# First attention of a gated two-layer block: the causal mask as marker rows and 32-column bands, and the second maxima in another place

## The chip, the cores and the metric

The kernel runs as one program on the 8 cores of one Trainium2 chip. Every core computes the first attention for all 32 sequences, because the feed-forward part behind it needs a maximum over the whole batch; only the last stages are divided, four sequences to a core. The metric is device microseconds (us) of the slowest core. The engines are TensorE (PE, its weight loads PEld), VectorE (DVE), ScalarE (ACT), GpSimd (POOL) and SyncE (SP), which here only issues transfers. Each engine works through its own queue in program order and waits at semaphores for the others.

## The reference, cut to what matters

The change touches only the first attention: 32 sequences of 100 queries, 16 heads of 16, and 100 keys, since the causal mask leaves out the other 261 of the 361.

```python
def _L0_xattn_ref(q, k, v, Wq, bq, Wk, bk, Wv, bv, Wo, bo, mask, causal):
    qh = (q @ Wq.T + bq).reshape(Bq, Tq, H, DK).transpose(0, 2, 1, 3)
    kh = (k @ Wk.T + bk).reshape(Bq, Tk, H, DK).transpose(0, 2, 1, 3)
    vh = (v @ Wv.T + bv).reshape(Bq, Tk, H, DK).transpose(0, 2, 1, 3)
    logits = jnp.einsum('bhqd,bhkd->bhqk', qh, kh) / jnp.sqrt(jnp.float32(DK))
    if causal:
        causal_mask = jnp.tril(jnp.ones((Tq, Tk), dtype=jnp.bool_))
        logits = jnp.where(causal_mask[None, None, :, :], logits, neg_inf)
    if mask is not None:
        logits = jnp.where(mask[:, None, None, :] != 0, logits, neg_inf)
    alphas = jax.nn.softmax(logits, axis=-1)
    context = jnp.einsum('bhqk,bhkd->bhqd', alphas, vh)
    return context @ Wo.T + bo

x = x + jnp.tanh(g_xattn[0]) * _L0_xattn_ref(_layernorm(x, axis=-1), ctx_1024, ctx_1024, ...)
```

Behind it stand a feed-forward part with quantised activations, a second cross attention with position bias, and a last projection. They are the same in both kernels.

## The kernel before

`stage_attn0` holds the first attention. Its outer loop is `for t in range(B + 2)`, one sequence per iteration; it is written out once for each engine, and the order in that text is the order of that engine's queue. Three sequences are in work at a time: in iteration t the scores of sequence t+1 are taken, sequence t is exponentiated, and sequence t-1 is multiplied with the values, projected and normalised (the x update follows one iteration later, on DVE).

For a sequence and a half h of its heads (8 heads) the steps are these. `scores(t, h)` on PE writes the two banks of `b_S` (100 queries x 8 heads x 100 keys). `greatest(t, h)` on DVE takes the row maxima (L952) and writes them, negated, in two bf16 parts into `b_minus` (L957, L959). `turn_minus(t, h)` on PE (L583) transposes them, and `place_minus` on ACT (L764) puts them as 16 more rows below the stacked query parts in `b_qs`. `shifted(t, r)` on PE writes four heads' transposed scores, already less the maximum, into one of three banks `b_ST`; `exps(t, r)` on ACT (L773) turns a bank into `b_p`. `weighted_v` on PE (L605) multiplies by the values, sixteen products of 17 columns, four of them at four column positions of the array (`tile_position=(0, r)`). ACT copies the sums to `b_o_sb` (L818), `turn_o` on PE (L86) transposes them into `b_M`, DVE divides by the row sums (L1023, L1025: `b_on`), PE transposes `b_on` and the normalised `b_xn` of the sequence before (`turn_rows`, L86), ACT takes the rounded part `b_onT_high` (L833) and DVE the remainder `b_onT_low` (L1044), and `out_product` on PE (L73, six products) ends the iteration. DVE begins the next iteration with the x update (L1005) from that product.

Every bank of scores is written by `masked`: one product of 400 columns first, which puts the causal mask and the padding of the keys into the whole bank (L553, from `b_pad_rhs` or `causal_rhs`), and then four products of 100 columns, one for each head (L556), which add to it.

The padding rows in `b_pad_rhs` and `b_pad_lhs` come by two small transfers for each sequence (`load_pads`, on SP); POOL fills the rest of those tiles once at the start.

Between these steps `between` puts pieces of other work: for t below 24 two pieces per iteration, which project a later group of four sequences. Their kinds repeat every four iterations: K (two key projections), V (values), X (transposes of the normalised rows), Q (queries). Each piece ends with a DVE step: `b_krest`, `b_qrest` (L874), `b_va` (L924) or `b_rowsT_low` (L930). Behind the V kind, ACT has four normalisations (L721) to do ahead of the next iteration. From t = 24 on the pieces are transposes of feed-forward weights and the own keys and values of the second attention.

## Time and profile before

| | |
|---|---|
| median of 3 runs | 633.09 us (632.44 to 633.21) |
| the profiled execution | 633.0 us, of which the span on the slowest core (core 7) is 631.2 us |
| first attention, about | 0 to 330 us |
| PE, DVE, ACT, POOL busy over the span | 79%, 73%, 65%, 29% |
| a bank's mask product (L553), 256 of them | 341 and 338 ns each as recorded |
| a head's product (L556), 1024 of them | 211 and 210 ns each as recorded |

Products on PE overlap, so the length recorded for one is more than what it costs; the step from the start of one to the start of the next is the cost. The idle time in brackets stands at the instruction that waited, with the engine that ended the wait.

### The profile page before, as it was taken

To read this page: it belongs to the slowest core of one execution; us is meant where nothing else is said; L and a number is where in the kernel's file an instruction comes from. 1 tells how busy PE (TensorE), PEld (TensorE's weight loads), DVE (VectorE), ACT (ScalarE), POOL (GpSimd) and SP (SyncE) were. 2 spreads that over 40 slices of the span, in tenths; PEclk is the share of its full clock that TensorE was granted. 3 is DMA by queue.
4 is the path that set the end of the run, shared out by engine and by line. 5 is a ranking of instruction groups with operands and counts; after the bars stand their busy time and mean duration, and the time that the engine had idled before them with its cause. 6 is when DMAs were issued, how large, how long until landed. Compare 5 with 4: busy or idle time off the path is not lost. (4 is left out here: it accounts for less than half of the span.)

```text
span 631.2 us, 13528 instructions; the slowest of 8 cores (624.0 to 631.2 us)
## 1 busy us (share of the span) xinstructions
...
## 2 busy tenths in 40 slices
...
DMA packets 48109, 65.44 MB, mean 104 GB/s; under 512 B 15494, under 2 KB 44523, under 8 KB 46091
## 3 DMA queue, kind: packets, MB, share of 16 engines
...
q10 hardware_dynamic: 1488, 1.29, 0.8%
q8 instruction: 40, 0.66, 0.5%
q14 instruction: 26, 0.21, 0.2%
...
## 5 line engine op out<-in xcount | busy, mean ns | idle before, releaser
L952 DVE TENSOR_REDUCE b_S<-b_S 100x8 f32<-100x800 f32 x64 | 63.7, 995 | 25.1 <-PE b_S L556 25.1
L764 ACT CAST b_qs<-b_ST 16x400 bf16<-16x400 f32 x128 | 56.0, 483 | 39.3 <-PE b_ST L583 38.5
L773 ACT ACTIVATE b_p<-b_ST 100x400 f32<-100x400 f32 x128 | 57.3, 500 | 5.3 <-PE b_ST L556 4.6
L73 PE MATMUL c_P<-up,late 128*128 128x400 f32 x288 | 54.8, 347 | 6.6 <-ACT up L1247 6.6
L73 PEld LDWEIGHTS c_P<-up,late 128*128 128x128 f32 x288 | 51.8, 188 | 9.4 <-ACT up L1247 9.3
L73 PE MATMUL c_P<-up,w_gate_high 128*128 128x400 f32 x192 | 51.8, 351 | 1.1 <-DVE up L1329 1.1
L1110 POOL TENSOR_TENSOR b_rstd<-b_ve,neg_half 100x1 f32<-100x1 f32 x32 | 17.8, 557 | 110.5 <-DVE b_ve L1013 110.5
L556 PEld LDWEIGHTS b_S<-b_ks,b_qs 96*100 96x100 bf16 x512 | 43.0, 128 | 6.2
L553 PE MATMUL b_S<-b_pad_rhs,ones_ident 101*100 101x400 bf16 x128 | 43.7, 341 | 4.0 <-issue 4.0
L556 PEld LDWEIGHTS b_ST<-b_qs,b_ks 112*100 112x100 bf16 x512 | 42.5, 127 | 6.0
L556 PE MATMUL b_S<-b_ks,b_qs 96*100 96x100 bf16 x512 | 45.4, 211 | 0.0
L556 PE MATMUL b_ST<-b_qs,b_ks 112*100 112x100 bf16 x512 | 44.9, 210 | 0.0
L553 PE MATMUL b_ST<-causal_rhs,b_pad_lhs 101*100 101x400 bf16 x128 | 43.3, 338 | 0.0
L86 PE MATMUL c_P<-ident,part 128*128 128x128 f32 x5 | 1.8, 393 | 52.4 <-DVE part L1422 32.8
L1903 DVE CUSTOM_DVE_ANT_0 h_biased<-h_S,late 100x361 f32<-100x361 f32 x64 | 32.4, 528 | 12.1 <-PE h_S L1615 11.9
L1995 POOL TENSOR_TENSOR h_rstd<-h_ve,neg_half 100x1 f32<-100x1 f32 x4 | 2.6, 646 | 127.3 <-DVE h_ve L117 127.3
L73 PEld LDWEIGHTS c_P<-up,w_gate_high 128*128 128x128 f32 x192 | 36.5, 193 | 1.7 <-DVE up L1329 1.7
L86 PEld LDWEIGHTS c_P<-ident,part 128*128 128x128 f32 x5 | 0.7, 171 | 53.5 <-DVE part L1422 33.2
L1247 ACT ACTIVATE gate<-c_P,scale 128x800 f32<-128x800 f32 x24 | 22.3, 929 | 22.1 <-PE c_P L73 22.1
L73 PE MATMUL c_P<-up,w_gate_low 128*128 128x400 f32 x96 | 33.6, 350 | 0.0
L1833 ACT ACTIVATE h_p<-h_p 121x600 f32<-121x600 f32 x24 | 16.9, 704 | 22.7 <-DVE h_p L1922 22.5
L605 PE MATMUL b_O<-b_p,b_va 100*17 100x100 f32 x1024 | 28.2, 250 | 0.0
...
## 6 DMA issues: line engine op xcount, KB each, us to landing
...
```

The source lines that it names most:

```text
L73: last = nc.tensor.matmul(out, left[a](c), right[b](c), start=(n == 0), stop=(n == len(terms) - 1))
L553: nc.tensor.matmul(out[0:T, 0:4 * T], lhs, rhs[:, :, :].rearrange("p a n -> p (a n)"), start=True, stop=False, skip_group_check=True)
L556: last = nc.tensor.matmul(out[0:T, j * T:(j + 1) * T], left(heads + j), right(heads + j), start=False, stop=True, skip_group_check=True)
L605: last = nc.tensor.matmul(OP[r:r + DV, g * T:(g + 1) * T], va[t // G % VSLOTS][0:T, t % G, head, :], p[2 * h + j // QUARTER][:, j % QUARTE ...
L764: nc.scalar.copy(qs[t // G % 2][STACK:ROWS, HALF * h + 4 * b:HALF * h + 4 * b + 4, t % G * T:(t % G + 1) * T], ST[(4 * t + 2 * h) % len(ST ...
L773: nc.scalar.activation(p[r][:, :, :].rearrange("p j n -> p (j n)"), ST[n % len(ST)][0:T, 0:4 * T], ACT.Exp).then_inc(p_ready, 1)
L952: dve.tensor_reduce(top.rearrange("p (a j) -> p a j", a=2), SC[:, :, 0:4 * T].rearrange("p a (j n) -> p a j n", n=T), AX_X, ALU.max)\
L1110: pool.tensor_tensor(rstd[:, :], ve[:, :], keep["neg_half"][0:T, 0:1], ALU.pow).then_inc(pow1, 1)
L1247: nc.scalar.activation((gate, up)[phase][:, m:m + 2, cols(group(phase, t))], P_[:, j % BANKS:j % BANKS + 2, 0:GT], ACT.Abs if phase and t ...
L1833: nc.scalar.activation(p[i % NP][:, :, :], p[i % NP][:, :, :], ACT.Exp).then_inc(p_ready, 1)
L1903: dve.tensor_tensor_reduce(biased[j % 2][:, :], SC[j % 2][:, 0:S], bias[0:T, HALF * h + j, 0:S], 1.0, -3.0e38, ALU.add, ALU.max, top[h][:, ...
L1995: pool.tensor_tensor(rstd0[:, :], ve0[:, :], keep["neg_half"][0:T, 0:1], ALU.pow).then_inc(rstd0_ready, 1)
```

## The change

The mask no longer comes by a product over the whole bank. The stacked parts of the queries and keys get 13 more rows (`MARKS`): one that carries the padding of the keys, and 12 that blank out the blocks of 32 columns that lie wholly beyond the diagonal, and the last four rows one by one. The four head products do that by themselves; the first of them clears the bank (`plain`). What is left of the mask, the diagonal bands, is added by three products of 32 output rows and 4 x 32 columns each, at three column positions of the array (`edges`). PE's queue is written in another order: the plain products of four banks stand together, and the bands behind them, in the first half of an iteration together with `weighted_v`, which moves behind them. `turn_minus` and the scores of the second half of the heads move ahead of `turn_rows`. `b_p` gets 6 places for 4.

`scores_plain` now waits for the finished `b_minus`, where `scores` waited for the row maxima. On DVE the second `greatest` of an iteration stands ahead of `b_onT_low`. On SP the 64 small padding transfers go; five transfers with the marker rows come ahead of `select_bits` at the start, the padding goes once through DRAM, and each group of four sequences loads one row of it with its keys. POOL no longer fills the padding tiles.

PE from the products with the values to the first piece, in an iteration of the K kind before (`b_p`: exponentials, `b_va`: values, `b_ST` and `b_S`: banks of transposed and plain scores; the second bank of `b_S` follows in the same two rows):

```order
L605 MATMUL b_O<-b_p0,b_va0 17x100 x4
L605 MATMUL b_O<-b_p1,b_va0 17x100 x4
L605 MATMUL b_O<-b_p2,b_va0 17x100 x4
L605 MATMUL b_O<-b_p3,b_va0 17x100 x4
L583 MATMUL b_ST0<-ones_ident,b_minus 112x100
L553 MATMUL b_ST1<-causal_rhs,b_pad_lhs0 100x400
L556 MATMUL b_ST1<-b_qs1,b_ks1 100x100 x4
L553 MATMUL b_ST2<-causal_rhs,b_pad_lhs0 100x400
L556 MATMUL b_ST2<-b_qs1,b_ks1 100x100 x4
L553 MATMUL b_S<-b_pad_rhs1,ones_ident 100x400
L556 MATMUL b_S<-b_ks1,b_qs1 100x100 x4
```

The same place now, from the transposed maxima to the first piece:

```order
L599 MATMUL b_ST0<-ones_ident,b_minus 125x100
L555 MATMUL b_ST1<-b_qs1,b_ks1 100x100 x4
L555 MATMUL b_ST2<-b_qs1,b_ks1 100x100 x4
L555 MATMUL b_S<-b_ks1,b_qs1 100x100 x8
L562 MATMUL b_ST1<-causal_rows,ones_ident 32x4x32 x3
L562 MATMUL b_ST2<-causal_rows,ones_ident 32x4x32 x3
L624 MATMUL b_O<-b_p0,b_va0 17x100 x4
L624 MATMUL b_O<-b_p1,b_va0 17x100 x4
L624 MATMUL b_O<-b_p2,b_va0 17x100 x4
L624 MATMUL b_O<-b_p3,b_va0 17x100 x4
L562 MATMUL b_S<-causal_rows,ones_ident 32x4x32 x6
L75 MATMUL b_PJ<-w_gate_high 128x400
```

The products with the values have moved from the head of the iteration to between the two sets of bands, and the four mask products of the half are twelve band products.

DVE from the row sums to the last piece's step, in an iteration of the K kind before (`b_M` holds the transposed outputs, `absmax` a maximum for the feed-forward part):

```order
L1023 RECIPROCAL b_rsum<-b_M 100x16
L1025 TENSOR_TENSOR b_on<-b_M,b_rsum 100x256
L874 SCALAR_TENSOR_TENSOR b_krest<-b_PJ,bk_sb,b_kp 128x400
L891 BN_AGGR b_mv<-b_st 100x2 x4
L893 TENSOR_SCALAR b_ve<-b_mv 100x4
L1036 TENSOR_REDUCE absmax<-b_xn 100x1
L1044 TENSOR_TENSOR b_onT_low<-b_M,b_onT_high 128x200
L952 TENSOR_REDUCE b_S<-b_S 100x8
L957 TENSOR_SCALAR b_minus<-b_S 100x8
L959 SCALAR_TENSOR_TENSOR b_minus<-b_S,b_minus 100x8
```

The same place now:

```order
L1050 RECIPROCAL b_rsum<-b_M 100x16
L1052 TENSOR_TENSOR b_on<-b_M,b_rsum 100x256
L902 SCALAR_TENSOR_TENSOR b_krest<-b_PJ,bk_sb,b_kp 128x400
L919 BN_AGGR b_mv<-b_st 100x2 x4
L921 TENSOR_SCALAR b_ve<-b_mv 100x4
L1063 TENSOR_REDUCE absmax<-b_xn 100x1
L980 TENSOR_REDUCE b_S<-b_S 100x8
L985 TENSOR_SCALAR b_minus<-b_S 100x8
L987 SCALAR_TENSOR_TENSOR b_minus<-b_S,b_minus 100x8
L1073 TENSOR_TENSOR b_onT_low<-b_M,b_onT_high 128x200
```

The three instructions of the maxima stand ahead of the remainder `b_onT_low`, for which `out_product` waits.

SP at the start, from the second group's rows to the stacked keys' loads, before and behind the change:

```order
L327 DMA b_x<-in_x 100x1024
L429 DMA b_ks<-in_select_bits 16x6400 x2
L401 DMA b_pad_rhs<-b_pads 1x4x100
L403 DMA b_pad_lhs<-b_pads 1x10x10
L313 DMA scratch_k<-b_kp 128x6x400
```

```order
L330 DMA b_x<-in_x 100x1024
L426 DMA b_ks<-in_key_marks 12x16x400
L429 DMA b_qs<-in_query_marks 13x16x400
L426 DMA b_ks<-in_key_marks 12x16x400
L429 DMA b_qs<-in_query_marks 13x16x400
L432 DMA b_minus<-in_turned_marks 100x13
L434 DMA b_ks<-in_select_bits 16x6400 x2
L436 DMA scratch_pads<-b_pads 32x100
L316 DMA scratch_k<-b_kp 128x6x400
```

Five transfers with marker rows and one store of the padding now stand ahead of the store of the first group's keys.

```diff
+EDGES = (32, 64, 96, 97, 98, 99)
+MARKS = 2 * len(EDGES) + 1
...
-    ROWS = STACK + 2 * HALF
+    PLAIN = STACK + MARKS
+    ROWS = PLAIN + 2 * HALF
...
-        pad_lhs, pad_rhs = ring("pad_lhs", SLOTS, [T + 1, T], BF16), ring("pad_rhs", SLOTS, [T + 1, 4, T], BF16)
         padded, pads = sb("padded", [B, T]), sb("pads", [B, T], BF16)
         minus = sb("minus", [T, ROWS], BF16)
-        p = ring("p", 4, [T, QUARTER, T])
+        p = ring("p", 6, [T, QUARTER, T])
...
+                    if name == "k0":
+                        sp.dma_start(tile[g % 2][STACK:STACK + 1, :, :],
+                                     dram["pads"][g:g + 1, :].rearrange("a (h n) -> a h n", h=1).to_broadcast([1, H, GT]))\
...
-                def load_pads(t):
-                    u = t % SLOTS
-
-                    wait_from_one(sp, st_mm, 4 * (t - SLOTS + 1))
-                    if t < SLOTS:
-                        sp.wait_ge(pads_built, 2 * (t + 1))
-                    sp.dma_start(pad_rhs[u][T:T + 1, :, :], pads[t:t + 1, :].rearrange("a (b n) -> a b n", b=1)
-                                 .to_broadcast([1, 4, T])).then_inc(pad_loaded[u], 16)
-                    sp.dma_start(pad_lhs[u][T:T + 1, :], pads[t:t + 1, :]).then_inc(pad_loaded[u], 16)
...
-                    sp.dma_start(ks[u][STACK:ROWS, :, :].bitcast(U16), ap["select_bits"]).then_inc(select_here, 16)
+                    sp.dma_start(ks[u][STACK + 1:PLAIN, :, :].bitcast(U16),
+                                 ap["key_marks"].rearrange("p (h n) -> p h n", h=1).to_broadcast([MARKS - 1, H, GT]))\
+                        .then_inc(marks_here, 16)
+                    sp.dma_start(qs[u][STACK:PLAIN, :, :].bitcast(U16),
+                                 ap["query_marks"].rearrange("p (h n) -> p h n", h=1).to_broadcast([MARKS, H, GT]))\
+                        .then_inc(marks_here, 16)
+                sp.dma_start(minus[:, STACK:PLAIN].bitcast(U16), ap["turned_marks"]).then_inc(marks_here, 16)
+                for u in range(2):
+                    sp.dma_start(ks[u][PLAIN:ROWS, :, :].bitcast(U16), ap["select_bits"]).then_inc(select_here, 16)
                 sp.wait_ge(mask_neg, 1)
-                load_pads(0)
+                sp.dma_start(dram["pads"].rearrange("g (b n) -> (g b) n", b=G), pads[:, :]).then_inc(pads_stored, 16)
                 wait_lowest(sp, 0, 0)
                 store_parts(sp, "k0", kp, 0, k_stored)
-                load_pads(1)
-                load_pads(2)
+                sp.wait_ge(pads_stored, 16)
                 load_parts("k0", ks, K_ORDER, 0, k_stored, ks_loaded)
...
-                def masked(out, lhs, rhs, heads, left, right):
-
-                    nc.tensor.matmul(out[0:T, 0:4 * T], lhs, rhs[:, :, :].rearrange("p a n -> p (a n)"),
-                                     start=True, stop=False, skip_group_check=True)
+                def plain(out, heads, left, right):
                     for j in range(4):
-                        last = nc.tensor.matmul(out[0:T, j * T:(j + 1) * T], left(heads + j), right(heads + j),
-                                                start=False, stop=True, skip_group_check=True)
+                        nc.tensor.matmul(out[0:T, j * T:(j + 1) * T], left(heads + j), right(heads + j),
+                                         start=j == 0, stop=False, skip_group_check=True)
+
+                def edges(out):
+
+                    for r in range(0, 96, 32):
+                        edge = slice(T - 32 - r, T - r)
+                        last = nc.tensor.matmul(out[r:r + 32, 0:4 * T].rearrange("p (a n) -> p a n", a=4)[:, :, edge],
+                                                keep["ones_ident"][0:T, r:r + 32],
+                                                keep["causal_rows"][:, edge].rearrange("p (a n) -> p a n", a=1)
+                                                .to_broadcast([T, 4, 32]),
+                                                start=False, stop=True, tile_position=(0, r), skip_group_check=True)
                     return last
 
                 def batch(t):
                     return (t // G) % 2, slice(t % G * T, (t % G + 1) * T)
 
-                def scores(t, h):
+                def scores_plain(t, h):
                     u, cols = batch(t)
                     if h == 0 and t % G == 0:
-                        pe.wait_ge(ks_loaded[u], 16 * len(K_ORDER) * (t // G // 2 + 1))
+                        pe.wait_ge(ks_loaded[u], 16 * (len(K_ORDER) + 1) * (t // G // 2 + 1))
                         pe.wait_ge(qs_loaded[u], 16 * len(Q_ORDER) * (t // G // 2 + 1))
-                    if h == 0:
-                        pe.wait_ge(pad_loaded[t % SLOTS], 2 * 16 * (t // SLOTS + 1))
                     if t == 0 and h == 0:
                         pe.wait_ge(built, TABLES)
-                    wait_from_one(pe, top_ready, 2 * t + h)
+                        pe.wait_ge(marks_here, 5 * 16)
+                        pe.wait_ge(blank, 1)
+                    wait_from_one(pe, minus_ready, 2 * t + h)
                     for a in range(2):
-                        last = masked(SC[:, a, :], keep["ones_ident"][:, :], pad_rhs[t % SLOTS], HALF * h + 4 * a,
-                                      lambda head: qs[u][0:STACK, head, cols], lambda head: ks[u][0:STACK, head, cols])
-                    last.then_inc(s_mm, 1)
+                        plain(SC[:, a, :], HALF * h + 4 * a,
+                              lambda head: qs[u][0:PLAIN, head, cols], lambda head: ks[u][0:PLAIN, head, cols])
+
+                def scores_edges():
+                    edges(SC[:, 0, :])
+                    edges(SC[:, 1, :]).then_inc(s_mm, 1)
+
+                def scores(t, h):
...
-                def shifted(t, r):
+                def shifted_plain(t, r):
 
                     n = 4 * t + r
                     u, cols = batch(t)
                     wait_from_one(pe, p_ready, n - len(ST) + 1)
 
                     pe.wait_ge(m_ready, n + 2 - r % 2)
-                    masked(ST[n % len(ST)], pad_lhs[t % SLOTS][:, :], keep["causal_rhs"], QUARTER * r,
-                           lambda head: ks[u][:, head, cols], lambda head: qs[u][:, head, cols]).then_inc(st_mm, 1)
+                    plain(ST[n % len(ST)], QUARTER * r,
+                          lambda head: ks[u][:, head, cols], lambda head: qs[u][:, head, cols])
+
+                def shifted_edges(t, r):
+                    edges(ST[(4 * t + r) % len(ST)]).then_inc(st_mm, 1)
...
+                    if main:
+                        turn_minus(t, 1)
+                        shifted_plain(t, 0)
+                        shifted_plain(t, 1)
+                    if ahead:
+                        scores_plain(t + 1, 0)
+                    if main:
+                        shifted_edges(t, 0)
+                        shifted_edges(t, 1)
                     if tail:
                         weighted_v(t - 1, 0)
                         weighted_v(t - 1, 1)
+                    if ahead:
+                        scores_edges()
                     if t == B:
                         piece(NPIECES - 2)
-                    if main:
-                        turn_minus(t, 1)
-                        shifted(t, 0)
-                        shifted(t, 1)
-                    if ahead:
-                        scores(t + 1, 0)
                     between(t, 0, piece)
                     between(t, 1, piece)
                     if tail:
@@ -670,8 +693,16 @@
                     if t == 0:
                         stream_ones(nc, M_[0:T, 0:4 * T], keep["ones_ident"], 4)
                     if main:
-                        shifted(t, 2)
-                        shifted(t, 3)
+                        shifted_plain(t, 2)
+                        shifted_plain(t, 3)
+                    if ahead:
+                        turn_minus(t + 1, 0)
+                        scores_plain(t + 1, 1)
+                    if main:
+                        shifted_edges(t, 2)
+                        shifted_edges(t, 3)
+                    if ahead:
+                        scores_edges()
                     between(t, 2, piece)
                     if tail:
 
@@ -680,9 +711,6 @@
                         turn_rows(xn, xn_ready, t - 2, C * T, xnT_mm)
                     if tail:
                         turn_rows(on, on_ready, t - 1, 0, onT_mm)
-                    if ahead:
-                        turn_minus(t + 1, 0)
-                        scores(t + 1, 1)
                     between(t, 3, piece)
...
-                    wait_from_one(act, pv_mm, 2 * (t - 1) + r // 2 + 1)
-                    nc.scalar.activation(p[r][:, :, :].rearrange("p j n -> p (j n)"), ST[n % len(ST)][0:T, 0:4 * T],
+                    wait_from_one(act, pv_mm, (n - len(p)) // 2 + 1)
+                    nc.scalar.activation(p[n % len(p)][:, :, :].rearrange("p j n -> p (j n)"), ST[n % len(ST)][0:T, 0:4 * T],
...
                     between(t, 2, whole)
+                    if ahead:
+                        greatest(t + 1, 1)
                     if tail:
                         dve.wait_ge(onT_ready, t)
                         wait_from_one(dve, xnT_ready, min(t - 1, B - 2))
                         dve.tensor_tensor(onT[1][:, :, :], M_[:, 0:C * T].rearrange("p (c n) -> p c n", c=C), onT[0][:, :, :],
                                           ALU.subtract).then_inc(onT_low, 1)
-                    if ahead:
-                        greatest(t + 1, 1)
...
+    place = np.arange(T)
+    bits = lambda rows: (np.ascontiguousarray(rows, np.float32).view(np.uint32) >> 16).astype(np.uint16)
+    is_query = np.stack([place >= 0] + [place >= T - e for e in EDGES] + [place >= e for e in EDGES])
+    is_key = np.stack([place >= e for e in EDGES] + [place >= T - e for e in EDGES])
+    a["query_marks"] = np.tile(bits(is_query), (1, G))
+    a["key_marks"] = np.tile(bits(np.where(is_key, NEG, 0.0)), (1, G))
+    a["turned_marks"] = rows(bits(is_query).T)
```

## Rows read from the trace of the kernel before

**Rows 1.** Busy by stretch: stretch, length; PE, PEld, DVE, ACT, POOL; granted clock; DMA.
```profile
180.00:200.00 20.00, 19.21 (x262) 16.97 (x263) 17.72 (x51) 15.05 (x35) 14.39 (x18) 1.00 0.65 148
```
**Rows 2.** Instructions in time, PE, an iteration's front; first two columns start, length.
```profile
188.43 0.28 PE L73 MATMUL b_M<-wo_low,b_onT_high 128*100 128x256 f32 x1
188.54 0.28 PE L73 MATMUL b_M<-wo_high,b_onT_low 128*100 128x256 f32 x1
188.75 0.88 PE L605 MATMUL b_O<-b_p,b_va 100*17 100x100 f32 x32
189.57 0.25 PE L583 MATMUL b_ST<-ones_ident,b_minus 100*112 100x100 bf16 x1
189.66 0.34 PE L553 MATMUL b_ST<-causal_rhs,b_pad_lhs 101*100 101x400 bf16 x1
189.83 0.35 PE L556 MATMUL b_ST<-b_qs,b_ks 112*100 112x100 bf16 x4
190.01 0.34 PE L553 MATMUL b_ST<-causal_rhs,b_pad_lhs 101*100 101x400 bf16 x1
```
**Rows 3.** Instructions in time, PE, where the four kinds begin and turn outputs.
```profile
192.25 0.60 PE L86 MATMUL b_M<-ident,b_o_sb 128*100 128x128 f32 x4
...
197.36 0.37 PE L605 MATMUL b_O<-b_p,b_va 100*17 100x100 f32 x8
...
201.16 0.60 PE L86 MATMUL b_M<-ident,b_o_sb 128*100 128x128 f32 x4
...
205.99 0.45 PE L605 MATMUL b_O<-b_p,b_va 100*17 100x100 f32 x12
209.32 0.64 PE L86 MATMUL b_M<-ident,b_o_sb 128*100 128x128 f32 x4 [0.48 <-ACT b_o_sb L818]
...
213.32 0.53 PE L605 MATMUL b_O<-b_p,b_va 100*17 100x100 f32 x14
...
216.79 0.60 PE L86 MATMUL b_M<-ident,b_o_sb 128*100 128x128 f32 x4
...
221.32 0.53 PE L605 MATMUL b_O<-b_p,b_va 100*17 100x100 f32 x14
```
**Rows 4.** Instructions in time, DVE, second half of the K kind's iteration.
```profile
193.47 0.25 DVE L1023 RECIPROCAL b_rsum<-b_M 100x16 f32<-100x16 f32 x1
...
194.10 0.62 DVE L874 SCALAR_TENSOR_TENSOR b_krest<-b_PJ,bk_sb,b_kp 128x400 f32<-128x400 f32 x1
...
195.12 0.41 DVE L1036 TENSOR_REDUCE absmax<-b_xn 100x1 f32<-100x256 f32 x1
...
195.78 0.99 DVE L952 TENSOR_REDUCE b_S<-b_S 100x8 f32<-100x800 f32 x1
...
197.00 0.17 DVE L959 SCALAR_TENSOR_TENSOR b_minus<-b_S,b_minus 100x8 bf16<-100x8 f32 x1
```
**Rows 5.** Groups by line, DVE, 70 to 260 us: busy us, mean ns, idle before.
```profile
L924 DVE TENSOR_TENSOR b_va<-b_PJ,bv_sb 100x512 f32<-100x512 f32 x11 | 7.5, 685 | 0.1
L930 DVE TENSOR_TENSOR b_rowsT_low<-b_PJ,b_rowsT_high 128x400 fp32r<-128x400 f32 x12 | 6.8, 565 | 0.0
L885 DVE BATCH_NORM_STATS2 b_st<-b_x 100x6 f32<-100x256 f32 x16 | 5.9, 413 | 0.0
```
**Rows 6.** Instructions in time, ACT, end of the V kind's iteration.
```profile
204.65 2.08 ACT L721 ACTIVATE b_rows<-b_x,b_off,b_rstd 100x256 f32<-100x256 f32 x4
```
**Rows 7.** Instructions in time, DVE, an iteration past t = 24.
```profile
260.73 0.37 DVE L1044 TENSOR_TENSOR b_onT_low<-b_M,b_onT_high 128x200 fp32r<-128x200 f32 x1 [1.37 <-ACT xnT L780]
```
**Rows 8.** Transfers of the first 70 us by queue: packets, MB, share of 16 engines.
```profile
q10 hardware_dynamic: 1488, 1.29, 7.3%
```
**Rows 9.** Instructions in time at the start, SP and PE.
```profile
19.69 0.41 SPq L313 DMA_DIRECT2D scratch_k<-b_kp  x1
...
29.86 1.84 SPq L98 DMA_DIRECT2D b_ks<-scratch_k  x3
...
46.93 0.34 PE L553 MATMUL b_S<-b_pad_rhs,ones_ident 101*100 101x400 bf16 x1 [4.00 <-issue]
```

45 lines of the change are left out of this document (18 added, 27 removed).

## The prediction

> **What bounds the kernel now.** I read the busy shares by stretch first, then the instructions in time of four successive iterations, then DVE's own rows in one of them. In the main loop PE is busy 19.21 of 20 us and DVE 17.72 [rows 1], with the granted clock at 1.00, the upper of the two levels (2.4 GHz). That looks like a PE bound, and the change takes work from PE. But DVE's share leaves at most 11% for anything that is taken from PE alone, and the question is in which order the two meet.
>
> The iterations repeat in four kinds. I let one begin 0.09 us ahead of the products with the values, where the output product ends, and cut it where the outputs are turned [rows 3], the first start in [rows 2]:
> K: 3.59 to the turn, 5.02 behind it, 8.61 in all.
> V: 3.89 and 4.74, 8.63.
> X: 3.42 and 3.91, 7.33.
> Q: 3.56 and 4.44, 8.00.
> Together 14.46 and 18.11, so 32.57 us for four sequences. In K, V and Q the turn follows PE's last piece with no wait shown; in X it waits 0.48 us for ACT [rows 3].
>
> **What the change does to the first half.** A bank costs 0.17 us for the mask product (189.66 to 189.83) and 0.18 for its four head products (189.83 to 190.01) [rows 2]. Four banks lose 4 x 0.17 = 0.68. The head products take 13 more rows, not more columns, so I leave them at 0.18. What the three bands of a bank cost is in no row; the nearest is the products with the values, which stand at four column positions in the same manner. 32 instructions of 100 columns take 0.82 us from the first to the next product [rows 2]. The last product before them takes 0.21 us to the start of the values where the one before it took 0.11 (188.43, 188.54, 188.75), so about 0.09 goes for the change of form; with as much on the way out, 0.64 to 0.73 is left, 20 to 23 ns for an instruction, where a 100-column bf16 product alone steps by 45 ns (0.18 / 4). So they run beside each other. One band of 128 columns is 128/100 x 45 = 58 ns; three beside each other cost about 0.06, three in a row 0.17. I take 0.06, and keep 0.17. Four banks: 0.24. The change of form is there already, since the values now stand among the bands. The first half loses 0.68 - 0.24, about 0.45 us, in K, V and Q.
>
> In X I give nothing. Its turn waits for ACT, and ACT comes from the four normalisations of V, which end at 204.65 + 2.08 = 206.73 [rows 6], 0.83 us into the X iteration (205.90). Today the products with the values cover that; now the turned maxima come first, and ACT still has to place them, take two exponentials and copy the sums.
>
> **The second half.** Here three instructions of maxima now stand between the turned outputs and `b_onT_low`, and the output product, which ends the iteration on PE, waits for that remainder; everything behind it in PE's queue, so the whole front of the next iteration, waits too. From the turn on DVE has this chain: turn 0.60 long [rows 3] and 0.04 to start; row sums and division 0.63 (193.47 to 194.10); the piece's step; absmax and remainder 0.66 (195.12 to 195.78); the maxima 1.22 and the last one's 0.17 [rows 4]; then 0.05 to PE and six product steps of 0.12 [rows 2]. Without the piece that is 4.09 us. The piece's step is 1.02 in K (194.10 to 195.12) [rows 4]; by its group and less 0.08 of overlap 7.5/11 - 0.08 = 0.60 in V, 6.8/12 - 0.08 = 0.49 in X; in Q 0.54 of the same form as K's and two statistics of 5.9/16 = 0.37, less the overlap 1.20 [rows 4, 5]. So V 4.69, X 4.58, Q 5.29, K 5.11. In K, DVE came 1.22 to the row sums (192.25 to 193.47) where 0.64 would do, because the steps left over from Q stand before it; I keep half of that, 0.29, and have 5.40.
>
> Against the halves of before: V -0.05, X +0.67, Q +0.85, K +0.38, together +1.85. The scores of the second heads are ready long before: turn_minus and two banks, one change of form more and twelve bands fit into the time in which DVE divides. So PE's saving there buys nothing, and the change of order on DVE costs its 1.4 us wherever the remainder had not been waiting anyway.
>
> Per four sequences -1.35 + 1.85 = +0.50; from t = 1 to 23 that is 5.75 x 0.50 = +2.9 us. A reading error of 0.15 per iteration is 3.5 us either way, and this I keep as its bound.
>
> A rule on the bands stands beside this. The values' rows let me take three bands as one. The Trainium skill (TensorE: Matmul & The Clock Gate, Part 3) has three column tiles at 2.38 times the speed of three in a row. By it a bank's bands would cost 0.17 / 2.38 = 0.07 for 0.06, an estimate, and the sum would be 0.7 us higher. The same skill (TensorEngine Tiling (Array Packing), Key Properties) says that a change of tiling mode drains the engine, and the 0.09 in rows 2 agrees; by it PE's whole saving in an iteration is at most 8 x 0.11 - 0.18, some 0.7 us.
>
> **Past t = 24** eight iterations remain. There DVE idles 1.37 us ahead of the remainder in the iteration shown [rows 7], waiting for ACT; the maxima fit in, so the order costs little, and the first half gains where PE and not ACT sets the turn. I take -0.25 each, -2.0 in all, between 8 x -0.7 = -5.6 and +2.8 (where a piece lies ahead of the maxima).
>
> **The start.** The first scores begin at 46.93, behind the loads of 29.86, behind the store of 19.69 [rows 9]. Ahead of that store the change puts four transfers of 12 or 13 rows x 16 heads of 800 bytes, 800 packets. The ACT queue's 1488 packets of 0.87 KB took 7.3% of 16 engines x 70 us [rows 8], 55 ns each; 800 of them are 44 us of engine time, 2.75 us over 16. Some falls into idle time of the engines; between 0 and 4 (with the issue of five more transfers) I take half, +1.4. POOL's fills and the 64 padding transfers go; nothing of the first 47 us or of the loop was seen waiting for them, so they give 0. The one row of padding per group, 16 packets, comes with keys loaded a group ahead: 0.
>
> **Sum.** 2.9 - 2.0 + 1.4 = +2.3 us on the profiled execution of 633.0 us (0.1 below the median of the runs): 635.3 us.
>
> **Rivals.** First, the remainder is not late: the second halves stay as they are, and the first halves give 0.45 in three kinds of four. Then 633.0 - 5.75 x 1.35 - 2.0 + 1.4 = 624.6, faster. For it speaks that PE is the busier engine and that maxima taken earlier let ACT place them earlier; against it that DVE's chain holds no wait in K [rows 4], so 1.4 us more has nowhere to go. It decides from where the output product starts no later after the turn than before, 3.7 to 4.0 us in V and Q. Second, the transfers with the marks vanish in idle time and the loop comes out 1 us better: 633 or so, no change. Third, the bands run one after another, 0.17 a bank: first halves of K, V and Q keep everything, 5.75 x 1.35 = 7.8 more, and the late ones give up their 2.0: 645. Against it speak the values' rows.
>
> **How the numbers follow.** The forecast has 0.5, the first rival 0.25, the second 0.2, the third 0.05. About 0.2% (1.3 us) is what a measurement of this kernel can tell. The forecast's own range is 632.5 to 639.5 (loop -3.5 to +3.5, start 0 to 4, late part -5.6 to +2.8, not all at one end); a tenth of it falls within 0.2% or below. The range that holds 8 in 10 leaves out the far half of the first rival and the third: 626 to 641. Faster 0.3, no change 0.21, slower 0.49.
>
> **What would show it.** Right: no 400-column mask products; three bands starting within 30 ns of each other and about 0.06 per bank; the X iteration near 8.0 and Q near 8.4 us, V near 8.1; an idle wait of PE ahead of the output product, for DVE's remainder, near 1 us in X and Q; DVE with no idle time between division and remainder; the first scores 0 to 4 us later than 46.93. Wrong: four sequences in less than 31.5 us; an output product that waits for nothing; bands 50 ns apart; the start earlier than now; or a granted clock that falls in the loop as PE gets idle time, which I do not count on since it is 1.00 in the stretch shown.

## The result, and the profile after

The changed kernel takes 639.81 us (median of 4 runs, 636.69 to 641.31) where the kernel before takes 633.15 beside it: a ratio of 1.0097, with a 95% interval of 1.0062 to 1.0133. Measured twice more beside the experiments it was 1.0116 (1.0067 to 1.0165) and 1.0083 (1.0056 to 1.0111). So it is slower by about 1%, as forecast. The time lies in the range that was to hold 8 in 10 (626 to 641), but 0.3 us above the forecast's own (632.5 to 639.5), and the loss is 6 to 7 us and not 2.3.

The profiled execution took 641.3 us, and its slowest core is core 5. From its page, the span, the busy times and two groups (out<-in, count, busy and mean ns, idle before):

```profile
span 639.5 us, 14459 instructions; the slowest of 8 cores (629.4 to 639.5 us)
...
PE 482.8 (76%) x5427; PEld 417.5 (65%) x5427; DVE 459.5 (72%) x1044; ACT 411.7 (64%) x714; POOL 178.0 (28%) x223
...
L555 PE MATMUL b_S<-b_ks,b_qs 109*100 109x100 bf16 x512 | 35.8, 215 | 11.7 <-issue 11.7
...
L75 PE MATMUL b_M<-wo_high,b_onT_high 128*100 128x256 f32 x64 | 20.9, 327 | 24.6 <-DVE b_onT_low L1073 24.4
```

PE is busy 482.8 us where it was 499.2, with 5427 products for 4915. A head's product still takes 215 ns as recorded (211 before), with its 13 more rows. And the output product now waits 24.4 us in all for DVE's remainder `b_onT_low`.

The bands, on core 4 in the second half of a K iteration (start, length):

```profile
91.89 0.54 PE L555 MATMUL b_S<-b_ks,b_qs 109*100 109x100 bf16 x8
92.36 0.29 PE L562 MATMUL b_ST<-causal_rows,ones_ident 100*32 100x128 bf16 x6
92.48 0.28 PE L562 MATMUL b_S<-causal_rows,ones_ident 100*32 100x128 bf16 x6
92.69 0.39 PE L88 MATMUL b_M<-ident,b_xn 100*128 100x100 f32 x2
```

Six bands, two banks' worth, step by 0.12 us (92.36 to 92.48), so 0.06 a bank. Eight head products of 0.045 would end at 92.25 and the bands begin at 92.36; six bands from 92.48 would end at 92.60 and the next product begins at 92.69: about 0.1 for each change of form, as [rows 2] had it.

Core 4 in the stretch of [rows 1] (length; PE, PEld, DVE, ACT, POOL; granted clock, DMA share, GB/s), where PE was busy 19.21 us:

```profile
180.00:200.00 20.00, 17.27 (x273) 15.43 (x273) 17.25 (x48) 15.62 (x38) 14.07 (x16) 1.00 0.68 156
```

The four kinds on core 4, which had no stall in this stretch (in brackets what PE waited for). An iteration ends 0.79 behind the first output product, and the row answers [rows 3]:

```profile
200.89 0.36 PE L75 MATMUL b_M<-wo_high,b_onT_high 128*100 128x256 f32 x1 [0.97 <-DVE b_onT_low L1073]
...
205.08 0.60 PE L88 MATMUL b_M<-ident,b_o_sb 128*100 128x128 f32 x4
...
209.00 0.37 PE L75 MATMUL b_M<-wo_high,b_onT_high 128*100 128x256 f32 x1 [0.26 <-DVE b_onT_low L1073]
...
213.29 0.65 PE L88 MATMUL b_M<-ident,b_o_sb 128*100 128x128 f32 x4 [1.03 <-ACT b_o_sb L846]
...
217.14 0.36 PE L75 MATMUL b_M<-wo_high,b_onT_high 128*100 128x256 f32 x1 [1.23 <-DVE b_onT_low L1073]
...
221.02 0.60 PE L88 MATMUL b_M<-ident,b_o_sb 128*100 128x128 f32 x4
...
225.53 0.36 PE L75 MATMUL b_M<-wo_high,b_onT_high 128*100 128x256 f32 x1 [1.19 <-DVE b_onT_low L1073]
...
229.43 0.60 PE L88 MATMUL b_M<-ident,b_o_sb 128*100 128x128 f32 x4
...
233.92 0.36 PE L75 MATMUL b_M<-wo_high,b_onT_high 128*100 128x256 f32 x1 [0.98 <-DVE b_onT_low L1073]
```

| kind | first half: before, forecast, measured | second half: before, forecast, measured |
|---|---|---|
| V | 3.89, 3.44, 3.40 | 4.74, 4.69, 4.71 |
| X | 3.42, 3.42, 3.50 | 3.91, 4.58, 4.64 |
| Q | 3.56, 3.11, 3.09 | 4.44, 5.29, 5.30 |
| K | 3.59, 3.14, 3.11 | 5.02, 5.40, 5.28 |

Together 33.0 us for four sequences where it was 32.57. And DVE in the X iteration, from the division on, has no gap:

```profile
214.27 0.42 DVE L1052 TENSOR_TENSOR b_on<-b_M,b_rsum 100x256 f32<-100x256 f32 x1
...
215.42 0.99 DVE L980 TENSOR_REDUCE b_S<-b_S 100x8 f32<-100x800 f32 x1
...
216.73 0.36 DVE L1073 TENSOR_TENSOR b_onT_low<-b_M,b_onT_high 128x200 fp32r<-128x200 f32 x1
```

So the steady loop came out as forecast, and it can't be the whole loss. I cut all eight cores at three marks: the first product of the scores, the first row sums (one of the 32 reciprocals into `b_rsum`), and the last row sums. The last column takes for each of the 31 steps between row sums the shortest of the eight cores, and adds these up:

| mean of eight cores, us | first scores at | to the first row sums | to the last | from there on | loop by its shortest steps |
|---|---|---|---|---|---|
| before | 44.9 | 20.5 | 263.5 | 298.7 | 263.3 |
| changed, first profile | 46.9 | 19.9 | 268.7 | 298.8 | 263.8 |
| changed, second | 47.6 | 20.2 | 266.7 | 298.3 | 264.0 |
| changed, third | 47.6 | 20.4 | 268.3 | 298.9 | 263.9 |

On the mean of the three profiles 2.5 us are lost ahead of the first scores (0.3 of it comes back), and 4.4 between the row sums. Of these the order by itself costs 0.6; the other 3.8 are stalls that fall on some cores and not on others. Before, the eight cores' loops took 263.4 to 263.7 us; now 264.5 to 272.7.

What a stall looks like, on core 4 in the iteration t = 4. First PE and DVE, instructions in time:

```profile
97.37 0.28 PE L75 MATMUL b_M<-wo_high,b_onT_high 128*100 128x256 f32 x1 [2.99 <-issue]
...
94.94 0.36 DVE L1073 TENSOR_TENSOR b_onT_low<-b_M,b_onT_high 128x200 fp32r<-128x200 f32 x1
```

The remainder was done at 95.30, and PE began 2.07 us later; "issue" says that no semaphore of the profile ended the wait. The transfers by queue (packets, MB, share of 16 engines) tell more. Queue q8 carries PE's own instructions, in packets of 16 KB. From 82.8 to 94.5 us core 4 shows none (the first row is all there is), from 94.5 to 96.1 one:

```profile
q1 hardware_dynamic: 527, 1.56, 69.2%
...
q8 instruction: 1, 0.02, 5.7%
```

Counted with its weight loads, the output product where PE stood is instruction 1467 of PE. Other stalls on "issue" stand at 2491, 3515, 4540 and 5051. All five are 187 or 188 modulo 256, and there are 44 such packets where there were 40. So I read a packet as PE's next 256 instructions. If it is asked for when PE enters the 256 ahead of them (core 4 did so at 84.5), it began 10 us later, behind other transfers, and PE went on 1.35 us after it had landed; less than 1.1 is not seen anywhere. I call a packet late when less than 1.6 us lie between its end and its first instruction. In the loop, 25 to 27 of 240 packets on the eight cores are late in the three profiles of the changed kernel; before, 3 of 208, and PE shows no idle time at these three. In the first profile these stalls make 2.7 us on the mean of the cores, and waits for the next group's queries 1.4.

A wait for queries, on core 7 at the scores of the seventeenth sequence. First the loads and their landing, then PE:

```profile
L100 SPq DMA_DIRECT2D b_qs<-scratch_q x4: 417/418/507, 173.8 to 175.3; - x4
...
DMA to landing us min/median/max: 5.7/8.1/10.3
...
185.66 0.90 PE L555 MATMUL b_S<-b_ks,b_qs 109*100 109x100 bf16 x8 [1.85 <-issue]
```

The last of the four loads lands at 175.3 + 10.3 = 185.6, and PE goes on at 185.66. In the order of before these scores stood behind the products with the values and two mask products, some 1.3 us further into the iteration.

The clock adds to it. Busy time by stretch on core 4 behind its stall (length; PE, PEld, DVE, ACT, POOL; granted clock, DMA share, GB/s):

```profile
98.13:101.54 3.41, 3.41 (x63) 3.09 (x61) 1.47 (x5) 1.87 (x5) 1.66 (x4) 0.50 0.83 248
```

Right behind the stall the granted clock is 0.50 (1.2 GHz) for 3.4 us. In the loop of the kernel before no core shows such a stretch; in the first profile of the changed one each of the eight shows one or two.

### The profile page after: what moved, and what is told of

It reads as the page before. It is cut to its first block and busy times, and to the rows that moved or that the text cites. A ratio compares the mean times of both kernels' runs of the same rounds, so it can differ in the third digit from the quotient of the medians.

```text
span 639.5 us, 14459 instructions; the slowest of 8 cores (629.4 to 639.5 us)
## 1 busy us (share of the span) xinstructions
PE 482.8 (76%) x5427; PEld 417.5 (65%) x5427; DVE 459.5 (72%) x1044; ACT 411.7 (64%) x714; POOL 178.0 (28%) x223
## 5 line engine op out<-in xcount | busy, mean ns | idle before, releaser
L792 ACT CAST b_qs<-b_ST 29x400 bf16<-29x400 f32 x128 | 56.0, 483 | 30.7 <-PE b_ST L599 29.7
L555 PE MATMUL b_S<-b_ks,b_qs 109*100 109x100 bf16 x512 | 35.8, 215 | 11.7 <-issue 11.7
L1923 DVE CUSTOM_DVE_ANT_0 h_biased<-h_S,late 100x361 f32<-100x361 f32 x64 | 32.5, 528 | 11.7 <-PE h_S L1635 11.4
L75 PE MATMUL b_M<-wo_high,b_onT_high 128*100 128x256 f32 x64 | 20.9, 327 | 24.6 <-DVE b_onT_low L1073 24.4
L555 PEld LDWEIGHTS b_S<-b_ks,b_qs 109*100 109x100 bf16 x512 | 30.5, 132 | 12.4 <-issue 12.4
L555 PE MATMUL b_ST<-b_qs,b_ks 125*100 125x100 bf16 x512 | 35.0, 212 | 0.0
L75 PEld LDWEIGHTS b_M<-wo_high,b_onT_high 128*100 128x100 f32 x64 | 10.5, 164 | 33.4 <-DVE b_onT_low L1073 33.1
L555 PEld LDWEIGHTS b_ST<-b_qs,b_ks 125*100 125x100 bf16 x512 | 31.8, 129 | 0.2
L624 PE MATMUL b_O<-b_p,b_va 100*17 100x100 f32 x1024 | 30.7, 253 | 0.0
```

The lines of the kernel that those rows point to most:

```text
L75: last = nc.tensor.matmul(out, left[a](c), right[b](c), start=(n == 0), stop=(n == len(terms) - 1))
L555: nc.tensor.matmul(out[0:T, j * T:(j + 1) * T], left(heads + j), right(heads + j), start=j == 0, stop=False, skip_group_check=True)
L624: last = nc.tensor.matmul(OP[r:r + DV, g * T:(g + 1) * T], va[t // G % VSLOTS][0:T, t % G, head, :], p[(4 * t + 2 * h + j // QUARTER) % le ...
L792: nc.scalar.copy(qs[t // G % 2][STACK:ROWS, HALF * h + 4 * b:HALF * h + 4 * b + 4, t % G * T:(t % G + 1) * T], ST[(4 * t + 2 * h) % len(ST ...
L1923: dve.tensor_tensor_reduce(biased[j % 2][:, :], SC[j % 2][:, 0:S], bias[0:T, HALF * h + j, 0:S], 1.0, -3.0e38, ALU.add, ALU.max, top[h][:, ...
```

## The experiments

**The changed kernel again, twice.** Two measurements without an edit, for comparison.

> The changed kernel itself once more, beside the three others on their chip. If its time depends on late arrivals of transfers (theory 2: stalls of PE for its own instructions, and for the groups' queries, both behind other transfers), the steps of the loop without stalls are again 33.07 us for four sequences on every core, while the stalls fall at the same places of PE's instructions with other lengths; 636 to 648 us. Rival (a fixed cost of the order): the same stalls with the same lengths as in the first profile, ratio 1.009 to 1.011.

Measured 1.0116 (1.0067 to 1.0165). The shortest steps add up to 264.0 us again (263.8 in the first profile), and the stalls lie at the same places with other lengths: at instruction 1467 they were 1.2, 1.4, 2.3, 0.9, 2.0, 0, 1.8, 0 us longer than the shortest on cores 0 to 7 in the first profile, now 1.8, 1.1, 0, 0, 0, 0, 2.0, 0. Theory 2's reading holds, the fixed cost doesn't.

> The changed kernel once more, as the measure for the three others on this chip. Both theories: ratio to the kernel before 1.006 to 1.017, first scores at 46.5 to 48 us on the mean of the cores, 2 to 6 places on each core where PE waits for the next 16 KB of its instructions. Rival to both (the first measurement was a chance): a ratio below 1.004.

Measured 1.0083 (1.0056 to 1.0111), 47.6 us to the first scores, 2 to 6 late packets on each core, as both theories had it; the result was no chance.

**128 more waits ahead of the loop.**

```diff
                 pe.wait_ge(zeroed, 1)
                 pe.wait_ge(select_here, 2 * 16)
+                for _ in range(128):
+                    pe.wait_ge(zeroed, 1)
                 for t in range(B + 2):
```

> The changed kernel with 128 more waits of PE on a semaphore that has long been reached, ahead of the loop; they do nothing but move PE's later instructions by 128 places. Theory 2 (some of PE's stalls in the loop, up to 3 us on a core, come at every 256th instruction, counted with weight loads, at places 187 of 256, and are late arrivals of the next 16 KB of PE's own instructions): the stalls at the output product of t = 4 and at the four other places of that kind vanish, and others of 0.3 to 2 us come 128 instructions away, place 59 or so of 256 in the old count; the sum of the stalls stays within a factor of two, the time within 3 us of the changed kernel. Rival (these stalls are waits for data or semaphores): they stay at the same instructions with the same lengths.

The stall at the output product of t = 4 is gone on all eight cores, and no other of the five places kept one. New ones stand at instructions 2494, 3517, 4540, 5566 and 6588 of PE, again 188 to 190 modulo 256. Two waits went into one instruction, so the shift was 64 and not 128. On core 7:

```profile
132.98 0.22 PE L562 MATMUL b_S<-causal_rows,ones_ident 100*32 100x128 bf16 x2
138.72 0.37 PE L562 MATMUL b_S<-causal_rows,ones_ident 100*32 100x128 bf16 x4 [5.52 <-issue]
...
177.54 0.28 PE L75 MATMUL b_M<-wo_low,b_onT_high 128*100 128x256 f32 x1 [0.84 <-issue]
```

PE stops for 5.5 us between the second and the third band of a bank, and between the first and the second of six products from the same tiles. Nothing that these wait for by the program can end there. That these stalls are late instructions is the best shown of all the causes. The time was 1.0225 (1.0187 to 1.0262), more than the 3 us that I allowed over the changed kernel: the added waits put the first row sums some 2.6 us later (22.8 us behind the first scores, for 19.9 to 20.4 as changed), and the stalls grew to 5.9 us.

**The second and third feed-forward weights one iteration later.**

```diff
-        W_LOADS, W_SCALES, W_START, W_STEPS = (2, 4, 6), (4, 6, 8), 5, 4 * 4 * len(w_names)
+        W_LOADS, W_SCALES, W_START, W_STEPS = (2, 5, 7), (4, 6, 8), 5, 4 * 4 * len(w_names)
```

> The changed kernel with one edit: the transfers of the second and third feed-forward weights (768 KB each) one iteration later. Theory 2 (the instructions that PE waits for at the output product of t = 4 lie in the transfers' queue behind that weight and the keys): this stall, 0.9 to 2.3 us on three to six of the eight cores as changed, falls below 0.5 us on nearly all; another place behind t = 5 may get one; 0 to 2 us faster than the changed kernel beside it. Rival (the group's keys alone, or something else, delay it): the stall at that place as before.

At instruction 1467 the stalls were 1.0, 1.0, 0, 1.2, 0, 0, 0.9, 0 us, 0.5 on the mean, where the changed kernel beside it had 1.3 and up to 2.6. (The edit also moves the loads of `wk1` and `wv1`, which are tied to the last of these weights, by one iteration.) The next packet, at 1725, came late instead on three cores (0.4 to 1.0). That a weight's transfer holds instructions up shows at this packet: it landed 3.2 to 6.6 us ahead of PE in the three profiles of the changed kernel, and 1.4 to 2.6 on all cores in the two runs with this edit. At 1467 the fall is not clear of chance, for the second profile of the changed kernel had 0.6 on the mean there too. Four cores kept a stall, so my "below 0.5 on nearly all" was wrong; the time did not move, 1.0087 (1.0055 to 1.0120).

**DVE's order of before.**

```diff
                     between(t, 2, whole)
-                    if ahead:
-                        greatest(t + 1, 1)
                     if tail:
                         dve.wait_ge(onT_ready, t)
...
                                           ALU.subtract).then_inc(onT_low, 1)
+                    if ahead:
+                        greatest(t + 1, 1)
```

> The changed kernel with DVE's order of before: the remainder b_onT_low ahead of the second maxima, all else as changed. Theory 1 (the prediction's: in the second halves DVE's chain, with 1.4 us of maxima in it, sets the output product): the output product waits no longer than in the kernel before and the four second halves shrink from 19.8 us to 17.4 to 18.1; but the maxima now end 1.39 us behind the remainder, PE needs only 0.05 + 0.72 us for the output product and begins the next iteration with the transposed maxima, so each iteration begins with a wait of some 0.6 us; four sequences 32.3 to 33.0 us (33.07 as changed), 636 to 640 us in all. Rival (DVE's order doesn't matter, the time is lost in stalls that are not of DVE): four sequences stay within 0.1 us of 33.07, with no new wait at the front.

Four sequences 33.15 us, a little over the 33.0 that I had as the upper end; the wait at the front is there in nearly all iterations, 0.35 to 0.55 us where I had 0.6. PE on core 1:

```profile
199.87 0.26 PE L599 MATMUL b_ST<-ones_ident,b_minus 100*125 100x100 bf16 x1 [0.55 <-DVE b_minus L987]
...
212.15 0.26 PE L599 MATMUL b_ST<-ones_ident,b_minus 100*125 100x100 bf16 x1 [0.36 <-DVE b_minus L987]
```

First halves grow by 0.44 to 0.58 us and second halves shrink by 0.27 to 1.03: the 1.4 us of maxima only change places. With 7 us of stalls in its loop the time was 1.0207 (1.0179 to 1.0234), 649 us where I had 636 to 640.

**The same, and the products with the values first.**

```diff
                     main, ahead, tail, behind = t < B, t < B - 1, 0 < t <= B, t > 1
+                    if tail:
+                        weighted_v(t - 1, 0)
+                        weighted_v(t - 1, 1)
                     if main:
                         turn_minus(t, 1)
```

> As e1_old_dve, and the products with the values again at the head of PE's iteration, where 0.82 us of them cover the end of the maxima; the bands and the head products stay as changed. Theory 1: neither the remainder nor the transposed maxima are waited for; first halves about 3.1 to 3.5 us and second halves near 4.2 to 4.8, four sequences 30.2 to 31.3 us, so 5.75 x 1.8 to 2.8 = 10 to 16 us less than as changed: 624 to 630 us. Rival (DVE's own load is the bound, so that no order helps): four sequences no better than 32.3 us, 635 us or more.

Four sequences 32.70 us and 1.0081 (1.0049 to 1.0113), 640 us where I had 624 to 630: my theory missed by 1.4 us a cycle and more, the rival's figure is the better one. Why shows in the waits of one cycle of four sequences (what waited for whom; us, times, longest). Before, core 7 from 188.75 to 221.32:

```profile
DVE b_onT_low L1044 <- ACT xnT L780: 0.9, 2, 0.5
...
PE b_M L86 <- DVE b_on L1025: 0.7, 1, 0.7
...
PE b_M L86 <- ACT b_o_sb L818: 0.5, 1, 0.5
...
ACT b_p L773 <- PE b_ST L556: 0.5, 2, 0.3
```

The changed kernel, core 4 from 201.68 to 234.71:

```profile
PE b_M L75 <- DVE b_onT_low L1073: 3.6, 4, 1.2
ACT b_p L801 <- PE b_ST L562: 3.0, 4, 1.3
```

And this one, core 6 from 162.34 to 195.00:

```profile
ACT b_p L801 <- PE b_ST L562: 2.5, 4, 0.8
DVE b_onT_low L1071 <- ACT xnT L808: 2.2, 4, 0.9
...
PE b_M L75 <- DVE b_onT_low L1071: 0.9, 1, 0.9
PE b_ST L599 <- DVE b_minus L987: 0.8, 1, 0.8
```

In the changed order PE gathers the bands of four banks behind all their head products. The exponentials (`b_p`) of the second half wait for the bands, 2.5 to 3.0 us a cycle for 0.5. ACT takes the rounded part of the turned rows behind the exponentials, and DVE takes the remainder behind that. In the changed kernel the second maxima fill exactly this time on DVE; without them DVE stands idle there.

**The bands of the shifted banks right behind their head products.** As the last kernel, with PE's second half like this:

```diff
                     if main:
                         shifted_plain(t, 2)
                         shifted_plain(t, 3)
-                    if ahead:
-                        turn_minus(t + 1, 0)
-                        scores_plain(t + 1, 1)
-                    if main:
                         shifted_edges(t, 2)
                         shifted_edges(t, 3)
-                    if ahead:
-                        scores_edges()
                     between(t, 2, piece)
...
                         turn_rows(on, on_ready, t - 1, 0, onT_mm)
+                    if ahead:
+                        turn_minus(t + 1, 0)
+                        scores(t + 1, 1)
                     between(t, 3, piece)
```

> DVE's order of before and the products with the values at the head, as in e2_old_dve_values_first, and in PE's second half the bands of the two shifted banks right behind their head products, ahead of the maxima and scores of the next sequence, which stand behind the turned rows again. Theory 3 (e2 gained nothing because the bands of the shifted banks came 0.9 us later, behind the scores: ACT's second pair of exponentials waited 0.5 to 0.8 us for them, the rounded part of the turned rows is queued behind the exponentials, and DVE then sat 0.4 to 0.9 us ahead of the remainder): that idle time falls below 0.3 us, four sequences 31.0 to 32.0 us (e2 32.70, before 32.57), and the time is 0 to 8 us below that of the kernel before in spite of the later start. Rival (DVE and ACT are the bound over two iterations whatever the order): four sequences 32.4 to 32.9 us, 1 to 5 us slower than before.

The wait of ACT for the bands goes from 2.5 to 0.8 us a cycle, and DVE's for ACT from 2.2 to 0.9 (two of 0.5 at most, so not quite below 0.3). The same view on core 4, 196.15 to 228.71:

```profile
PE b_M L88 <- DVE b_on L1049: 1.5, 4, 0.9
...
DVE b_onT_low L1068 <- ACT xnT L805: 0.9, 2, 0.5
ACT b_p L798 <- PE b_ST L562: 0.8, 3, 0.4
PE b_M L88 <- ACT b_o_sb L843: 0.7, 1, 0.7
```

So the mechanism of theory 3 is shown, but not its size: four sequences took 32.35 us, 0.2 below the kernel before and between the two expectations. PE has less to do and waits for DVE's division and ACT's copy instead, 2.2 us a cycle for 1.2 before. The time was 1.0088 (1.0057 to 1.0119), and not 0 to 8 us below the kernel before, since the late start and the stalls are still there (47.3 us to the first scores, 4 us in the loop).

**DVE's new order in the kernel before.**

```diff
                     between(t, 2, whole)
+                    if ahead:
+                        greatest(t + 1, 1)
                     if tail:
                         dve.wait_ge(onT_ready, t)
...
                                           ALU.subtract).then_inc(onT_low, 1)
-                    if ahead:
-                        greatest(t + 1, 1)
```

> The kernel before with one edit: the second maxima ahead of the remainder b_onT_low on DVE. Theory 1 (the order costs its 1.4 us wherever the remainder is what the output product waits for, less the slack it has): second halves K +0.65, V 0 to +0.2, X +0.7, Q +0.85, so four sequences 34.4 to 35.0 us for 32.57, 5.75 x 2.2 = 10 to 14 us slower: 643 to 650 us. Rival (maxima taken earlier give it back at the next iteration's front): first halves shorter by as much, within 3 us of the kernel before.

Slower by 4.6% (1.0463, 1.0429 to 1.0497), 30 us where I had 10 to 14. First halves give nothing back, which rules the rival out. Second halves grow by 0.5 (K), 0.55 (V), 1.4 (X) and 0.9 (Q), 3.3 a cycle for my 2.2, for in the old order of PE the second scores come behind the turned rows, and DVE waits for them ahead of the maxima: 0.28 and 0.49 us in two successive iterations on core 2. By its shortest steps the loop takes 285.8 us for 263.3. The other 8 us lie on cores whose clock fell. On core 0, around an output product that waited 1.41 us:

```profile
150.00:154.60 4.60, 3.04 (x33) 2.54 (x33) 3.74 (x12) 3.80 (x10) 4.35 (x4) 1.00 0.80 182
154.70:158.10 3.40, 3.40 (x40) 2.73 (x41) 1.66 (x5) 0.06 (x1) 1.33 (x3) 0.50 0.92 254
```

A step between row sums with such a stretch takes 10.37 us, the same step without it 8.87, so one costs 1.5 us. Core 2 waited the same 1.41 us at that place and kept its clock, so a wait of this length does not decide it alone.

**The marker rows behind the store.** The first slot's four transfers (its select bits among them) behind the store of the first keys, the second slot's behind the next store.

```diff
-                for u in range(2):
-                    sp.dma_start(ks[u][STACK + 1:PLAIN, :, :].bitcast(U16),
...
                 store_parts(sp, "k0", kp, 0, k_stored)
+                sp.dma_start(ks[0][STACK + 1:PLAIN, :, :].bitcast(U16),
...
+                    .then_inc(marks_here, 16)
...
                 store_parts(sp, "k0", kp, 1, k_stored)
+                sp.dma_start(ks[1][STACK + 1:PLAIN, :, :].bitcast(U16),
...
+                    .then_inc(marks_next, 16)
```

> The changed kernel with the marker rows of the first slot issued behind the store of the first group's keys, those of the second slot behind the store of the second group's. Theory 1 (the marker rows ahead of the store hold it up): from the issue of that store to the load behind it 7.5 to 9 us on all cores (before 7.7 to 10.2; as changed 8.9 to 15.7), the first scores 2 to 3 us earlier on the mean of the cores than the 46.9 us as changed, the whole 2 to 4 us faster: 636 to 638 us. Rival (the new wait for the stored padding or chance between the cores makes the start late): store to load stays at 9 to 15 us, and the time is unchanged within 1 us.

SP's transfers on core 5 of the changed kernel, where the first scores began at 51.88:

```profile
11.18 3.44 SPq L429 DMA_DIRECT2D b_qs<-in_query_marks  x1
...
18.61 0.38 SPq L316 DMA_DIRECT2D scratch_k<-b_kp  x1
34.26 1.23 SPq L100 DMA_DIRECT2D b_ks<-scratch_k  x3
```

And on core 5 of this one, where they began at 45.19:

```profile
19.20 0.39 SPq L316 DMA_DIRECT2D scratch_k<-b_kp  x1
...
24.21 1.54 SPq L100 DMA_DIRECT2D b_ks<-scratch_k  x3
```

From the store to the load behind it: 5.1 us on the mean of the cores, where before it was 8.5 and as changed 11.5 to 11.7. So what stands ahead of the store does hold it up. Not all of the 6.5 us is the marker rows', for the select bits move too, and these stood ahead of the store before the change as well; the change itself added the step from 8.5 to 11.5 and more, 3.0 us, which is more than I had allowed. The first scores come at 45.0, 1.9 earlier. But the whole was 1.0194 (1.0159 to 1.0230): PE's loop begins with a wait for all select bits, and I had moved the second slot's behind it, so the first row sums came 27.7 us after the first scores. That was a fault of the edit.

**The second slot's marker rows with a semaphore of their own.** They stand ahead of the second group's keys, and only the fifth sequence waits for them.

```diff
+                sp.dma_start(ks[1][STACK + 1:PLAIN, :, :].bitcast(U16),
...
+                    .then_inc(marks_next, 16)
                 load_parts("k0", ks, K_ORDER, 1, k_stored, ks_loaded)
...
                         pe.wait_ge(qs_loaded[u], 16 * len(Q_ORDER) * (t // G // 2 + 1))
+                    if t == G and h == 0:
+                        pe.wait_ge(marks_next, 3 * 16)
```

> The changed kernel with the first slot's marker rows behind the store of the first group's keys, and the second slot's with their own semaphore ahead of the second group's keys, waited for only at the fifth sequence (in e4_marks_late the loop's start still waited for the second slot's select bits, which cost 6 us). Theory 1 on the start: the first scores 1.5 to 3 us earlier on the mean of the cores than as changed, 44 to 45.5 us, the first products with the values 16 to 17.5 us behind them, and 2 to 4 us less in all than the changed kernel beside it. Rival (the transfers only move the wait): the first scores earlier, but the first products with the values no earlier than as changed, and no gain.

The first scores at 46.1, the first row sums 20.2 behind them, so the start is 1.5 us earlier than in the changed kernel beside it (47.6). Then it is lost again at the fifth sequence, on seven of the eight cores: its first scores wait 5.01 us on core 7. 1.0162 (1.0135 to 1.0188). The rival was right that moving the transfers moves the wait and gains nothing, but not on the place: it had the wait at the first products with the values, and these came earlier too.

**The marker rows spread by POOL.**

```diff
+                sp.dma_start(stage[STACK + 1:PLAIN, 0, :].bitcast(U16), ap["key_marks"]).then_inc(stage_here, 16)
+                sp.dma_start(stage[STACK:PLAIN, 1, :].bitcast(U16), ap["query_marks"]).then_inc(stage_here, 16)
...
+                        pool.tensor_copy(tile[u][STACK:PLAIN, :, :],
+                                         stage[STACK:PLAIN, n, :].rearrange("p (h n) -> p h n", h=1)
+                                         .to_broadcast([MARKS, H, GT])).then_inc(spread, 1)
```

> The changed kernel with the marker rows loaded once (38 KB hmm: 3 transfers of 26 rows in all) and spread over the 16 heads by POOL, which is idle at that time, in place of four transfers of 160 to 170 KB. Theory 1 on the start (the bytes ahead of the store and the loads of the first groups' keys make the start late): from the store of the first keys to the load behind it 7.5 to 9 us, first scores at 44.5 to 45.5 us on the mean of the cores (as changed 46.9 and 47.6, before 44.9), the first products with the values no later than 16 to 17 us behind them, no wait at the fifth sequence, 2 to 4 us faster than the changed kernel beside it. Rival (chance between the cores, or the wait for the stored padding): first scores still above 46.5 us, no gain.

From the store to its load 4.5 us, but the store itself came 3.9 us later and the first scores at 49.0: 1.0120 (1.0087 to 1.0152), no gain. What the bytes alone cost can't be read from it, for the edit brought a delay of its own. On core 4, POOL and DVE:

```profile
11.21 5.55 POOL L1106 COPY b_ks<-b_stage 13x6400 bf16<-13x6400 bf16 x1
16.82 5.52 POOL L1106 COPY b_qs<-b_stage 13x6400 bf16<-13x6400 bf16 x1
...
11.29 5.53 DVE L1006 CAST ones_ident<-q_w_up 101x100 bf16<-101x100 f32 x1
...
18.95 4.23 DVE L892 TENSOR_TENSOR b_kp<-b_krest,b_kp 128x800 bf16<-128x800 f32 x1
```

Two DVE instructions that take 0.19 and 0.99 us in the changed kernel get done here only once a copy of POOL has ended (16.76 and 22.34 us). The second of them writes what the store stores.

> The edits of e10_pool_marks and e11_w_late together. Theories 1 and 2: 3 to 6 us faster than the changed kernel beside it, ratio to the kernel before 1.000 to 1.006, since the order of the loop by itself is worth nothing either way (four sequences 33.07 us for 32.57, given back at the fifth and ninth sequence and past the 24th). Rival (the order itself costs the whole difference): no better than 1.008.

These two last edits together (the weights later, the rows by POOL): 1.0104 (1.0067 to 1.0141), first scores at 49.7. Above the 1.006 that I gave, so the rival's figure (no better than 1.008) came out. But the first scores come 2.1 us later than in the changed kernel beside it, for the same reason as in the last run, and the loop by its shortest steps is 263.8 us for 263.9; so it says nothing on the order either way.

## Why the prediction was right, and where it was wrong

**The cost of the parts on PE: right.** 0.06 us for a bank's bands and about 0.1 for a change of form, both taken from the products with the values [rows 2]; the head products at 0.18 in spite of 13 more rows.

**The halves of the four kinds: right,** each within 0.12 us, and for the reason given: no gap on DVE from the division to the remainder, PE waiting 1.2 us in X and Q, and X's first half waiting for ACT. That four sequences lose 0.5 us was the step the direction of the forecast hung on. From the first row sums to those of t = 23 the order cost 2.0 us by the shortest steps where the sum had 2.9; at t = 5, 7 and 9, behind the iterations in which DVE scales a weight, it cost nothing on the sum (-0.04, +0.16 and -0.16 us where the same step costs 0.23 elsewhere), which I had not looked at.

**PE's saving buys nothing: right, as far as orders were tried.** I argued it for the second halves. The first rival had 31.2 us a cycle (32.57 - 1.35) if the remainder were not late. Of three other orders none came under 32.35: with DVE's old order either the turned maxima, or the exponentials behind the late bands, or the division took the wait's place. Equally, the new order on DVE is only bearable with the new order of PE; in the old one it costs 22 us without a stall.

**Past t = 24: the sum near, its working not.** From there on -1.5 us for -2.0. But the single steps lie between -0.9 and +0.7 us where I had -0.25 for each, so that they add up is luck.

**The start: the mechanism right, the size too small.** The sum had +1.4, half of a bound of 2.75 that counted the packets' own time [rows 8]. Measured 2.0 to 2.7 us to the first scores, and on single cores 5 (46.9 to 51.9 for the latest core, [rows 9]). The step that failed is "some falls into idle time": the store waits behind all of it (11.5 us to its load for 8.5), and only its 0.2 to 0.7 us earlier issue comes back.

**Missing from the sum: the stalls, 3.8 us of the 6.6.** The sum had no term for PE's supply with instructions, nor for the queries of the next group. A granted clock that falls in the loop it named as a sign of being wrong, and this sign came: one or two such stretches on each core. Order, start and stalls make 0.6, 2.2 and 3.8 us, where the sum had 0.9, 1.4 and nothing. So the direction was right, but more than half of the loss is of a kind that neither the forecast nor a rival had; that the time still lies in the wide range is luck. The change raises PE's instructions from 4915 to 5427 products, each with its weight load, in the same time, and asks for the group's queries earlier in the iteration; the trace of before showed the loop's transfers, but nothing waiting for them, and I took "no wait seen" for "no wait near". The margin could have been read: three packets there had landed only 1.4 to 1.5 us ahead of PE.

The two orders with the values first show that the waits for the queries come from the place of the scores in PE's queue, and not from slower transfers. In these two runs the queries' loads land no sooner (6.4 us on the median, for 6.0 to 6.2 as changed), but the waits for them come to 0.2 to 0.3 us on the mean of the cores, for 1.4 to 1.6 in the three profiles of the changed kernel.

The Trainium skill (Runtime: NRT & Kernel Launch, Instruction fetch mechanics) says that an engine fetches the next 16 KB of instructions while it executes the current ones, and calls the cost mostly hidden. Here the size agrees (256 instructions of PE a packet). The hiding holds for nine packets in ten and fails for the 25 to 27 late ones of 240, with up to 5.5 us of PE lost at one packet in the run with the added waits.

What stays open: why the kernel with the values first (32.70 us a cycle, as many PE instructions) had only 6 late packets on all cores and 0.9 us of stalls, and the others with the changed products 21 to 38 (DVE's new order in the kernel before: 3, as without it). How the requests and the transfers fall against each other may decide it; no run shows this. And which idle time brings the lower clock is not settled either.
